# Transformer block of eight sequences: other orders of work at the start and the end, four input projections in three fp32r passes, and square sums added on GpSimd

**Profiler page.** One profiled execution on the slowest core, in us unless ns is written; L12 is line 12 of the kernel. 1 busy time (PEld: TensorE's weight loads), 2 busy tenths in 40 slices (PEclk: granted clock), 3 DMA queues, 4 the chain that ended last, 5 costly groups with the idle time before them and its releaser, 6 DMA issues.

```text
span 122.5 us, 2195 instructions
## 1 busy us (share of the span) xinstructions
PE 116.6 (95%) x816; PEld 89.7 (73%) x816; DVE 76.9 (63%) x155; ACT 58.3 (48%) x113; POOL 42.4 (35%) x62
## 2 busy tenths in 40 slices
PE   6979799999999999999999999999999999999990
PEld 6967578657676744888878888887888888878860
DVE  2869895879776636579990976864366355245342
ACT  4395467877787678997026589210111101110100
POOL 1026144976847840699988600000000000000000
PEclk9999999999999999999999999999999999999999
DMA  3799990000000000000000000000400000000004
GB/s 61 240 344 386 389 342 5 3 0 5 3 5 0 0 8 0 0 0 0 0 5 0 0 0 0 0 0 0 171 5 0 0 0 0 0 0 3 0 0 171
DMA packets 5210, 6.58 MB, mean 54 GB/s; under 512 B 720, under 2 KB 3152, under 8 KB 5200
## 3 DMA queue, kind: packets, MB, share of 16 engines
q1 hardware_dynamic: 5056, 6.44, 15.2%
q10 hardware_dynamic: 144, 0.00, 0.1%
HBM read 5.40 MB, written 1.05 MB: 53 GB/s over the span
## 4 chain that ended last, share of the span: by engine, by line
PE 93%; DVE 3%; ACT 1%; issue 1%; POOL 1%; DVEq 0%; POOLq 0%
PE r_banks L227 11%; PE r_banks L229 11%; PE r_banks L228 11%; PE x_bank L273 7%; PE x_bank L227 7%; PE x_bank L229 7%; PE x_bank L228 7%; PE r_banks L301 4%; PE x_bank L342 3%; PE r_banks L316 3%; PE r_banks L240 3%; PE y_bank L284 3%; PE v_bank L342 2%; PE v_bank L246 2%; PE x_bank L357 2%; PE r_banks L323 1%
## 5 line engine op out<-in xcount | busy, mean ns | idle before, releaser
L741 DVE TENSOR_TENSOR act<-r_banks,gate 128x512 f32<-128x512 f32 x16 | 11.0, 689 | 22.6 <-PE r_banks L229 16.5
L560 ACT ACTIVATE gate<-r_banks 128x512 f32<-128x512 f32 x16 | 9.3, 595 | 31.8 <-PE r_banks L229 25.4
L227 PE MATMUL r_banks<-h_h,w_h 128*128 128x512 f32 x60 | 23.8, 397 | 0.0
L229 PE MATMUL r_banks<-h_h,w_l 128*128 128x512 f32 x60 | 23.7, 396 | 0.0
L228 PE MATMUL r_banks<-h_l,w_h 128*128 128x512 f32 x60 | 23.6, 393 | 0.0
L841 POOL TENSOR_TENSOR w_l<-w_s,w_h 128x512 fp32r<-128x512 f32 x12 | 17.1, 1449 | 2.3 <-ACT w_h L477 2.2
L745 DVE TENSOR_TENSOR act_l<-act,act_h 128x512 fp32r<-128x512 f32 x16 | 14.0, 875 | 0.5
L229 PEld LDWEIGHTS r_banks<-h_h,w_l 128*128 128x128 f32 x60 | 11.3, 188 | 2.8
L228 PEld LDWEIGHTS r_banks<-h_l,w_h 128*128 128x128 f32 x60 | 11.3, 188 | 2.8
L227 PEld LDWEIGHTS r_banks<-h_h,w_h 128*128 128x128 f32 x60 | 11.3, 188 | 2.6
L227 PE MATMUL x_bank<-act_h,w_h 128*128 128x512 f32 x32 | 12.7, 398 | 0.0
(11 more groups left out here) (126 smaller groups left out, 190.7 us busy)
## 6 DMA issues: line engine op xcount, KB each, us to landing
w_s<-in_weights SPq DMA_DIRECT2D x13, 256.0 KB, 6.6
x<-in_x_t SPq DMA_DIRECT2D x3, 256.0 KB, 5.4
out_t<-x SPq DMA_DIRECT2D x3, 256.0 KB, 2.0
tw_s<-in_tw SPq DMA_DIRECT2D x2, 256.0 KB, 4.1
wqkv_s<-in_wqkv SPq DMA_DIRECT2D x1, 320.0 KB, 5.0
x<-in_x_t SPq DMA_DIRECT2D x2, 128.0 KB, 2.7
out_t<-x SPq DMA_DIRECT2D x2, 128.0 KB, 1.9
ident<-in_consts SPq DMA_DIRECT2D x1, 64.0 KB, 4.9
```

What stands on the lines that cost most here:

```text
L227: pe.matmul(dst, wh, xh, start=first, stop=False)
L229: return pe.matmul(dst, wl, xh, start=False, stop=last)
L560: nc.scalar.activation(gate[:, n % 2, :], r_banks[:, n % 2, :], ACT.Silu).then_inc(g_free, 1)
L741: ve.tensor_tensor(act[:, n % 2, :], r_banks[:, 2 + n % 2, :], gate[:, n % 2, :], ALU.mult).then_inc(u_free, 1)
```

**Old kernel.**

| what | before |
|---|---|
| median of 3 runs | 124.44 us (124.13 to 124.47) |
| profiled execution, its own time | 124.33 us |
| span of that execution | 122.5 us |
| TensorE busy | 116.6 us (95%) |
| VectorE busy | 76.9 us (63%) |
| ScalarE busy | 58.3 us (48%) |
| GpSimd busy | 42.4 us (35%) |
| TensorE's share of the chain that ended last | 93% |
| TensorE's granted clock | 1.0 of full speed |

**Task.**

```python
# x: 8 x 128 x 256, t: 8 x 256; 8 query heads, 1 key/value head of 32, inner width 1024, all fp32
def ada_rms(x, t, w, tw):
    n = x * jax.lax.rsqrt(jnp.mean(jnp.square(x), axis=-1, keepdims=True) + EPS)
    scale = t @ tw.T
    return n * (w * (1.0 + scale))[:, None, :]
...
h = ada_rms(x, time_emb, ln1_w, ln1_tw)
q = (h @ Wq.T).reshape(b, s, NQ, HD).transpose(0, 2, 1, 3)
k = (h @ Wk.T).reshape(b, s, NKV, HD).transpose(0, 2, 1, 3)
v = (h @ Wv.T).reshape(b, s, NKV, HD).transpose(0, 2, 1, 3)
q = apply_rope(q, pos_ids)
k = apply_rope(k, pos_ids)
qg = q.reshape(b, NKV, g, s, HD)
scores = jnp.einsum('bkgsd,bktd->bkgst', qg, k) / jnp.sqrt(jnp.float32(HD))
attn = jax.nn.softmax(scores, axis=-1)
ctx = jnp.einsum('bkgst,bktd->bkgsd', attn, v)
...
x = res + ctx @ Wo.T
res = x
h = ada_rms(x, time_emb, ln2_w, ln2_tw)
mlp = jax.nn.silu(h @ Wg.T) * (h @ Wu.T) @ Wd.T
return res + mlp
```

**Change tried.**

- Start: the scores of batch 0 come before the square sums of batches 2 and 3, and the first half of batch 3's projection comes ahead of the transpose of the first maxima. VectorE makes the second gain before the first maxima, not after them. ScalarE and GpSimd take squares earlier.
- Projections of batches 4 to 7: three fp32r passes in place of one fp32 product. GpSimd cuts the scaled inputs (two casts and two subtractions of 128x512) and subtracts for the weights' low part; ScalarE cuts the weights' high part.
- Weight chunks: two subtractions of GpSimd move from the attention steps to behind the second norm's low part, ahead of the contexts of batches 5 to 7.
- Second norm of the first half: GpSimd adds the two squares, TensorE sums one tile, after the values of batch 5.
- The last maxima are copied by VectorE, not by ScalarE.
- End: the last two down tiles finish output rows 0 to 127 first; the other rows go into two banks of 256 columns, one after the other, and what they had so far is added to x ahead of that.

```diff
 TAB_STEPS = 13
-CUTS_BY_STEP = (1, 1, 1, 1, 1, 0, 0, 0)
-RESTS_BY_STEP = (1, 1, 1, 1, 0, 1, 0)
+CUTS_BY_STEP = (0, 1, 1, 1, 1, 0, 0, 0)
+RESTS_BY_STEP = (0, 0, 1, 1, 0, 1, 0)
 SIN_TABLE = "trig_and_small"
...
         wh_ready, wl_ready = sem("wh_ready"), sem("wl_ready")
+        wqkvh_ready, wqkvl_ready, normh_ready, norml_ready = sem("wqkvh_ready"), sem("wqkvl_ready"), sem("normh_ready"), sem("norml_ready")
         woh_ready, wol_ready, ctxh_ready, ctxl_ready = sem("woh_ready"), sem("wol_ready"), sem("ctxh_ready"), sem("ctxl_ready")
...
         acth_ready, actl_ready = sem("acth_ready"), sem("actl_ready")
-        down0_done, down_done = sem("down0_done"), sem("down_done")
+        down0_done, down_done, lastdown_done = sem("down0_done"), sem("down_done"), sem("lastdown_done")
+        ypart_ready = sem("ypart_ready")
         y_ready, stored = sem("y_ready"), sem("stored")
...
 
+        wqkv_h, wqkv_l = act_h[:, 0:KT, 0:QKV], act_l[:, 0:KT, 0:QKV]
...
         def ctx_bank(b):
...
         y_parts = [(0, half(0)), (1, half(0)), (0, half(1)), (1, toks(HB, 2)), (1, toks(HB + 2, 2))]
+        last_parts = [(0, x_bank[0], slice(0, HT)), (1, v_bank, slice(0, HT // 2)), (1, y_bank, slice(HT // 2, HT))]
 
...
                     pe.wait_ge(norm_ready, b + 1)
-                else:
+                elif b < 4:
                     pe.wait_ge(norm_late_ready, b // 2)
...
                     pe.wait_ge(v_ready, last + 1)
+                if b >= 4:
+                    pe.wait_ge(wqkvl_ready, 1)
+                    pe.wait_ge(norml_ready, b // 2 - 1)
+                    for k in ks:
+                        mm = three_pass(qkv_bank(b)[:, 0:QKV], h2_h[:, k, toks(b)], h2_l[:, k, toks(b)], wqkv_h[:, k, :],
+                                        wqkv_l[:, k, :], first=k == 0, last=k == KT - 1)
+                    mm.then_inc(qkv_done, 1)
+                    return
                 for k in ks:
...
                 pe.wait_ge(x2_ready, 1)
-                for k in range(KT):
-                    pe.wait_ge(sq2_ready, k + 1)
-                    mm = pe.matmul(x_bank[0][:, :], ones[:, :], square2[:, k, :], start=k == 0, stop=k == KT - 1)
-                mm.then_inc(ss2_done, 1)
+                pe.wait_ge(sq2sum_ready, 1)
+                pe.matmul(x_bank[0][:, :], ones[:, :], square2[:, 0, :], start=True, stop=True).then_inc(ss2_done, 1)
 
...
 
-            def down(h, i):
+            def down(h, i, i_end=IT):
                 n = h * IT + i
...
                     mm = three_pass(x_bank[m][:, :], w_h[:, chunk, r], w_l[:, chunk, r], act_h[:, n % 3, :], act_l[:, n % 3, :],
-                                    first=i == 0, last=i == IT - 1)
+                                    first=i == 0, last=i == IT - 1 or m == 1 and i == i_end - 1)
                     if m == 0 and i == IT - 1:
...
                 mm.then_inc(down_done, 1)
...
+            def last_downs(h):
+                for m, dst, cols in last_parts:
+                    for i in (IT - 2, IT - 1):
+                        n = h * IT + i
+                        chunk = gate_chunk(i) + 2
+                        pe.wait_ge(wl_ready, chunk)
+                        pe.wait_ge(actl_ready, n + 1)
+                        r = slice(i % 2 * D + m * P, i % 2 * D + (m + 1) * P)
+                        mm = three_pass(dst[:, cols], w_h[:, chunk, r], w_l[:, chunk, r], act_h[:, n % 3, cols],
+                                        act_l[:, n % 3, cols], first=m == 1 and i == IT - 2, last=i == IT - 1)
+                    mm.then_inc(lastdown_done, 1)
 
...
             project(2, (0,))
-            pe.wait_ge(qk_ready, 1)
+            scores(0)
             first_squares(2)
-            scores(0)
             project(2, (1,))
             turn_qk(1)
+            project(3, (0,))
             turn_top(0)
...
                 scores_t(s)
+                if s >= 1:
+                    values(s - 1)
                 if s == B - 2:
                     sum_squares()
-                if s >= 1:
-                    values(s - 1)
                 if s == 0:
-                    project(3)
+                    project(3, (1,))
                 if s + 2 < B:
...
                     if i >= 2:
-                        down(h, i - 2)
+                        down(h, i - 2, IT if h == 0 else IT - 2)
                     if h == 0 and i == 4:
                         sum_squares_cut()
-                down(h, IT - 2)
-                down(h, IT - 1)
+                if h == 0:
+                    down(h, IT - 2)
+                    down(h, IT - 1)
+                else:
+                    last_downs(h)
 
...
             def take_top(b):
+                if b == B - 1:
+                    return
                 act_e.wait_ge(tt_done, b + 1)
...
                 copy(w_h[:, n, :], w_s[:, n, :]).then_inc(wh_ready, 1)
...
+            def cut_wqkv():
+                act_e.wait_ge(ld_wqkv, 16)
+                copy(wqkv_h, wqkv_s[:, :, :]).then_inc(wqkvh_ready, 1)
 
...
             take_qk(0)
+            square_x(3)
             root1(2)
-            square_x(3)
+            square_x(4)
             take_qk(1)
             take_top(0)
-            square_x(4)
+            cut_wqkv()
             for s in range(B):
...
                 if s == B - 3:
+                    cut_weights(1)
                     square_x2(0, 0)
...
                         copy(ones_r[:, :], ones[:, :]).then_inc(onesr_ready, 1)
-                        act_e.wait_ge(sq2sum_ready, 1)
+                        act_e.wait_ge(sq2sum_ready, 2)
                         copy(square_h[:, :], square2[:, 0, :]).then_inc(sq2h_ready, 1)
...
 
-            def residual2(h):
-                for m, cols in y_parts[:KT] if h == 0 else y_parts[KT:]:
+            def residual2():
+                for m, cols in y_parts[:KT]:
                     if m == 0:
-                        dve.wait_ge(down0_done, h + 1)
+                        dve.wait_ge(down0_done, 1)
                     else:
-                        dve.wait_ge(down_done, IT * (h + 1))
-                    ve.tensor_tensor(x[:, m, cols], x_bank[m][:, cols.start - h * HT:cols.stop - h * HT], x[:, m, cols],
-                                     ALU.add).then_inc(y_ready, 1)
+                        dve.wait_ge(down_done, IT)
+                    ve.tensor_tensor(x[:, m, cols], x_bank[m][:, :], x[:, m, cols], ALU.add).then_inc(y_ready, 1)
...
+            def last_residual2():
+                dve.wait_ge(down_done, 2 * IT - 2)
+                ve.tensor_tensor(x[:, 1, half(1)], x_bank[1][:, :], x[:, 1, half(1)], ALU.add).then_inc(ypart_ready, 1)
+                for n, (m, src, cols) in enumerate(last_parts):
+                    dve.wait_ge(lastdown_done, n + 1)
+                    if n == 1:
+                        dve.wait_ge(ypart_ready, 1)
+                    to = y_parts[KT + n][1]
+                    ve.tensor_tensor(x[:, m, to], src[:, cols], x[:, m, to], ALU.add).then_inc(y_ready, 1)
 
...
             rotate(1)
+            gain(v_bank, C_LN2, gain2, scale2_done, 1, gain2_ready)
             maxima(0)
-            gain(v_bank, C_LN2, gain2, scale2_done, 1, gain2_ready)
             scale_turn(2)
...
                     residual1(0, 0)
+            dve.wait_ge(tt_done, B)
+            dve.wait_ge(s2_done, B - 2)
+            ve.tensor_copy(top_t[:, (B - 1) % 2, :], y_bank[:, 3 * S:4 * S]).then_inc(toptr_ready, 1)
             scale_h2(0)
...
                         rest_h2(1)
-                residual2(h)
+                if h == 0:
+                    residual2()
+            last_residual2()
 
...
 
+            def rest_wqkv():
+                pool.wait_ge(wqkvh_ready, 1)
+                gp.tensor_tensor(wqkv_l, wqkv_s[:, :, :], wqkv_h.bitcast(F32), ALU.subtract).then_inc(wqkvl_ready, 1)
...
+            def cut_norm(p):
+                r = toks(2 * p, 2)
+                pool.wait_ge(norm_late_ready, p)
+                gp.tensor_copy(h2_h[:, :, r], norm[:, :, r]).then_inc(normh_ready, 1)
+                pool.wait_ge(normh_ready, p - 1)
+                gp.tensor_tensor(h2_l[:, :, r], norm[:, :, r], h2_h[:, :, r].bitcast(F32), ALU.subtract).then_inc(norml_ready, 1)
...
             def rest_wo():
...
 
-            def gain_x2(h):
-                for k in range(KT):
+            def gain_x2(h, ks=range(KT)):
+                for k in ks:
                     if h:
...
 
-            def add_squares2():
-                pool.wait_ge(sq2_ready, 2 * KT)
+            def add_squares2(h):
+                pool.wait_ge(sq2_ready, KT * (h + 1))
                 gp.tensor_tensor(square2[:, 0, :], square2[:, 0, :], square2[:, 1, :], ALU.add).then_inc(sq2sum_ready, 1)
...
             scale_x(1)
+            pool.wait_ge(turn_ready, 2)
             add_squares(1)
...
             pool.wait_ge(topz_ready, 1)
+            add_squares(2)
             cut_top(0)
-            add_squares(2)
             add_squares(3)
+            cut_norm(2)
```

(20 more changed lines are left out.)

**Forecast.** TensorE was taken to bound the kernel, busy 116.6 of 122.5 us. The sum 124.44 - 0.7 - 0.5 - 0.25 - 0.25 + 1.2 gave about 123.9, set at 123.8 us for a possible partial fit, between 122.5 and 124.8.

**After the run.** The edit hardly moved the run time (-0.34%).

| what | before | after |
|---|---|---|
| median, 20 runs each | 124.40 us (123.72 to 124.64) | 123.89 us (123.38 to 124.19) |
| ratio | | 0.9966 (0.9951 to 0.9981) |
| span of the profiled execution | 122.5 us | 122.2 us |
| TensorE busy | 116.6 us | 115.4 us |
| GpSimd busy | 42.4 us | 48.6 us |

The median fell by 0.51 us. TensorE has 1.2 us less to do and GpSimd 6.2 us more.

A forecast was written before the change was run, and what follows sets the result against it.

The forecast's parts named there:

- start: gap at the first maxima filled: TensorE's 0.89 us wait for the first maxima, filled by batch 3's half projection of about 0.55 us: 0.7 us gained.
- four projections in fp32r passes: Projections of batches 4 to 7: about 0.9 us each instead of 1.1; of 0.7 us saved, 0.5 counted.
- second norm: one sum in place of two: Sum over squares falls from 1.9 to about 1.0 us but waits for a GpSimd addition: 0.25 us gained.
- the two chunks on GpSimd: Behind the second norm, GpSimd's work moves some 2.4 us, less 0.85 idle and 0.29 slack: TensorE stalls about 1.2 us.
- the end: Only one 256-column VectorE addition stays behind the last product; the split costs some 0.1 us: 0.25 us gained.
- the allowance that the two subtractions might fit into GpSimd's wait for the contexts: Behind the second norm, the two moved subtractions may partly fit into that wait: 123.8 us instead of about 123.9.
- The strongest way to the other side: Attention steps: 5.7 us of GpSimd cuts delay the maxima's cut, eating gains while the stall stays: 125.0 us; slower, chance 0.19.

**Why the prediction was right.**

The prediction said 123.8 us, between 122.5 and 124.8, faster with a chance of 0.57; the changed kernel takes 123.89 us against 124.40, a ratio of 0.9966 (0.9951 to 0.9981).

**Main cause of the outcome.** Everything that the change wins up to the first gate product, 1.22 us, is lost again by 70 us, because two weight chunks (2.55 us of GpSimd work) were moved from the attention steps to behind the second norm. GpSimd's queue then has no gap from 48.2 to 69.5 us, and TensorE waits 0.96 us for its last piece: the square sums of the second half stand 22.55 us behind the first gate product, 1.2 us more than before (21.34). With that move alone, the kernel before took 125.69 us, a ratio of 1.0106, and had the same wait of 0.96 us. With the late projections back in fp32 and the move kept, the kernel took 124.74 us and kept the wait; with the move undone as well it took 123.41 us, the wait was gone and the 21.33 us were back. (These two medians overstate the move: of the difference between the two profiled executions, 0.80 us lie ahead of the first transposes, where their work is the same. From there to the square sums undoing the move won 0.87 us, 1.2 at the wait less some 0.35 in the attention steps.) What is left as gain is about that of the new end: with the end alone the kernel before took 123.87 us, a ratio of 0.9966 (0.9936 to 0.9995).

**The sum, term by term** (from the starts of the same products in the two traces):

| term | predicted | measured |
|---|---|---|
| start: gap at the first maxima filled | -0.7 us | -0.62 us (first transposes to scores 2 in 7.87 us, before 8.49) |
| four projections in fp32r passes | -0.5 us | -0.56 us (scores 2 to 6 in 15.26 us, before 15.82) |
| second norm: one sum in place of two | -0.25 us | -0.15 us (scores 7 to first gate 7.30 us, before 7.45) |
| the two chunks on GpSimd | +1.2 us | +1.2 us |
| the end | -0.25 us | -0.3 us in the span of the run with the end alone, -0.5 us in its median |

The measured terms come to -0.4 us, and -0.3 in this pair of executions, as the first transposes of the changed kernel stood 0.11 us later (11.17 against 11.06); the spans differ by 0.3 us, the medians by 0.5.

- The start: the size was nearly right, one reason was not. The forecast was that the maxima hardly come earlier, as VectorE is busy with batch 1 and the second gain. VectorE was busy until 13.06 us, but before, it had waited 0.39 us for the scores and began the maxima at 13.54, so they came 0.48 us earlier, with the scores ahead of the square sums. The gain from the first transposes on is the same in all five profiled kernels with the new front, 7.86 or 7.87 us in place of 8.49 or 8.50 in the three with the old one.
- The projections: passes of 320 columns follow each other every 0.146 us, six take 0.87 us against 1.08. Only three of the four paid: the steps fell from 3.93 to about 3.75 us, but the first, 4.04 us long in both kernels, ended when the cut of the maxima was done (22.76 us, their transpose at 22.82).
- The second norm: the product waits 0.51 us for GpSimd's addition, and then the last exponentials stand behind the root on ScalarE and TensorE waits 0.42 us for them. Before, the same product also came late, and the gap ahead of it is only 0.29 us longer now. The halved sum gives 0.96 us, of which about 0.15 is left.
- The chunks: the mechanism is the one forecast, and the size came out with luck. The forecast was some 2.4 us of shift less 0.85 us of idle time less 0.29 us of slack, 1.2 us. Against the first gate product, the queue behind the contexts shifted by 2.82 us: 2.1 us at the first context and 0.7 as two context pieces ran longer. The seven chunk subtractions behind them then took 10.08 us in place of 10.72, which the sum had not foreseen; with the 0.85 us of idle time, the last piece came 1.3 us late. Of the slack 0.15 us was the hand-over to TensorE (that much lies between the two even now, when TensorE waits), so it absorbed only 0.14, and the product came 1.2 us late. A shift 0.4 us too small and slack 0.15 us too large were made up for by 0.64 us of faster subtractions.
- The step that failed is the allowance that the two subtractions might fit into GpSimd's wait for the contexts. The time given for it was 0.1 us. They could not fit: GpSimd idled 2.76 us just ahead of them, as it is held until VectorE has finished the norm. Without that hold the kernel took 125.06 us, because VectorE's two multiplications then took 3.50 us in place of 1.29, and the gates and the contexts came late. So the room in the queue is there, but these subtractions, which read two tiles from SBUF, cost more beside VectorE's multiplications than they win.
- The strongest way to the other side, that 5.7 us of new cuts on GpSimd delay the maxima in several steps, did not come about: the new cuts took 5.3 us, and no wait over 0.3 us for the cut of the maxima is left in the changed kernel. It is close, though. With the two chunks put back among those cuts the kernel took 124.94 us and TensorE waited 1.6 us for the maxima in four places. So the fp32r cuts and the two chunks do not both fit there, and the two parts of the change belong together: three passes save about 0.55 us on TensorE, and moving the chunks out of their way costs 1.2 us.

What stays open: the end alone is worth 0.3 us by the spans of the profiled executions and 0.5 us by the medians, and its interval holds both. The new start and the second norm were not run by themselves; their sizes are read from the traces. Why the seven subtractions ran faster in their later place is not shown. With the two chunks back in the attention steps, whether the projections are fp32 or fp32r, two steps take 4.15 us; that this comes from the context cuts behind the subtractions is read from GpSimd's rows and was not run.

**What to carry to other kernels.**

When a cheaper product on the limiting engine needs preparation elsewhere, follow the helper's queue to its next deadline, not only through the stage where the product stands: the work moved there, less the idle time and the slack behind it (here 2.4 us less 0.85 and 0.29), gave the price of 1.2 us before anything was run, though its parts were each off by 0.15 to 0.6 us. A helper that shows as 40% busy can still have no gap for 20 us. A wait on a helper can keep two engines apart; taking it away here moved the loss to a place that cost more. And where the start of a kernel scatters by 0.8 us between executions, compare traces from the first common product on.

**What the runs showed of the hardware.**

- VectorE and GpSimd, both reading two 128x512 fp32 tiles from SBUF, slow each other: VectorE's two multiplications took 3.50 us beside GpSimd's two subtractions, and 1.29 us alone; GpSimd's took 2.95 us, and 2.55 alone. Of the loss, 2.2 us fall on VectorE and 0.4 on GpSimd. The Trainium skill, page "SBUF — State Buffer", section "Who interferes with whom", puts it thus: "only the shared port pair causes contention, and it's an exclusive lock". The trace comes near to that: one after the other the four would take 3.84 us, and they took 3.50, so some 0.3 us did overlap. The multiplications took 1.76 and 1.82 us, where 0.65 us of their own and a whole subtraction of 1.28 would be 1.93.
- Passes of 320 columns in fp32r came every 0.146 us and passes of 256 columns every 0.12 us (118.07, 118.19, 118.31 us at the end), against 0.233 us for 512: in this range the time follows the columns, with no floor at the 0.188 us that each weight load's row reads.
